# Second scan stage rewritten on all five engines: full-width step operations, GpSimd's states moved to 1, 5, 7, ..., 15

## What was changed

The stage m1 gets functions of its own on every engine (scan_m1, scan_loads_m1); m2 keeps the old ones. GpSimd takes states 1, 5, 7, 9, 11, 13, 15, so that in window k of its loop it makes the term of pair k+2 and then the product of pair k; VectorE takes state 3. The two small PSUM banks become one two-bank tile (pp), through which all projections, the scale, the step size and the output projection of m1 pass in turn. Step size, evictions and the residual run full width, in half as many instructions. TensorE's loop goes by pairs: in each window a spread, one other projection, and the sum of the pair two windows back. The output projection and residual of an item come two items later. The z projection reads its second half from the shifted rows in partitions 64 to 127. Output weights get a tile of their own (wout). The diff, cut to its core:

```diff
+POOL_1 = (1, 5, 7, 9, 11, 13, 15)
+DVE_1 = tuple(s for s in range(NS) if s not in POOL_1)
...
+            def scan_loads_m1(ph):
...
+                LOAD_AT = {0: 2, 1: 3, 3: 4, 4: 5, 5: 6}
+                def body(q, first, left):
+                    if first:
+                        shifted(q)
+                        load_rates(q)
+                        save(q)
+                        shifted(q + 1)
+                        load_b1(q, 0)
+                        load_b1(q, 1)
+                        load_c1(q, 0)
+                    for w in range(NS // 2):
+                        if w + 1 < NS // 2:
+                            load_c1(q, w + 1)
+                        elif left > 0:
+                            load_c1(q + 1, 0)
+                        if w in LOAD_AT:
+                            load_b1(q, LOAD_AT[w])
+                        if w == 5 and left > 0:
+                            save(q + 1)
+                        if w == 6 and left > 0:
+                            load_b1(q + 1, 0)
+                        if w == 7 and left > 0:
+                            load_b1(q + 1, 1)
+                        if w == 0 and left > 0 and not first:
+                            shifted(q + 1)
+                        if w == 1:
+                            load_out(q)
+                        if w == 2 and left > 1:
+                            load_weights(q + 2)
+                        if w == 4 and left > 0:
+                            load_rates(q + 1)
...
+            def scan_m1(ph):
...
+                def body(q, first, left):
+                    if first:
+                        block_in(q)
+                        block_in(q + 1)
+                        input_term(q, 0)
+                    for k in range(NS // 2):
+                        if k == 0 and not first and left > 0:
+                            block_in(q + 1)
+                        if k < 6:
+                            input_term(q, k + 1)
+                        if k == 7 and left > 0:
+                            input_term(q + 1, 0)
+                        product(q, k)
...
+            def scan_m1(ph):
...
+                def scale_out(m):
+                    wait(act, ph.xp, m.n)
+                    act.wait_ge(ph.sc_mm, m.n + 1)
+                    nc.scalar.activation(rstd, pp_flat[0:C, :], ACT.Ln, bias=eps_c[0:C, :]).then_inc(ph.sc_ev, 1)
+                    act.wait_ge(ph.sc_ev, m.n + 1)
+                    nc.scalar.activation(rstd, rstd, ACT.Exp, scale=-0.5).then_inc(ph.rstd, 1)
+                def silus(m):
+                    act.preload_act_table_set(SILU)
+                    act.wait_ge(ph.x_ev, 2 * m.n + 2)
+                    wait(act, ph.du, m.n - 1)
+                    nc.scalar.activation(us[m.par][:, 0, :], raw[:, 0, :], ACT.Silu).then_inc(ph.us, 1)
+                    wait(act, ph.yz, m.n - 1)
+                    nc.scalar.activation(us[m.par][:, 1, :], raw[:, 1, :], ACT.Silu).then_inc(ph.us, 1)
+                    act.preload_act_table_set(LN_EXP)
+                def dt_out(m):
+                    bias = wpre[m.par][:, ph.col["dt_b"]:ph.col["dt_b"] + 1]
+                    act.wait_ge(ph.dt_mm, m.n + 1)
+                    act.wait_ge(ph.us, 2 * m.n + 2)
+                    nc.scalar.activation(absx, pp_flat, ACT.Abs, bias=bias)
+                    nc.scalar.activation(relu, pp_flat, ACT.Relu, bias=bias).then_inc(ph.dt_ev, 1)
...
+                def front(m, w):
+                    if w == 2:
+                        z_out(m)
+                    if w == 3:
+                        x_out(m, 0)
+                    if w == 4:
+                        x_out(m, 1)
+                        silus(m)
+                        dt_out(m)
+                    if w == 5:
+                        exp_part(m)
+                        bc_out(m)
+                        square_part(m)
+                    if w == 6:
+                        log_part(m)
+                def body(q, first, left):
+                    if first:
+                        for m in (q, q + 1):
+                            square_in(m)
+                            scale_out(m)
+                        for w in range(NS // 2):
+                            front(q, w)
+                        dt_copy(q)
+                        decay_sb(q, 0)
+                    for w in range(NS // 2):
+                        if w != 1:
+                            decay_ps(q, 2 * w + 1)
+                        if w < 7:
+                            decay_sb(q, 2 * w + 2)
+                        if w == 0:
+                            decay_sb(q, 3)
+                        if w == 0 and not first and left > 0:
+                            scale_out(q + 1)
+                        if left > 0:
+                            front(q + 1, w)
+                        if w == 1 and left > 1:
+                            square_in(q + 2)
+                    if left > 0:
+                        dt_copy(q + 1)
+                        decay_sb(q + 1, 0)
...
+            def scan_m1(ph):
...
+                def sum_pair(q, k):
+                    pe.wait_ge(ph.prod, NS // 2 * q.n + k + 1)
+                    for h in range(2):
+                        for j in range(2):
+                            i = nc.tensor.matmul(ypsum[:, h, :], ident[:], prod[RING_OF[q.par][k]][:, j, HALVES[h]],
+                                                 start=False, stop=(k == NS // 2 - 1 and j == 1))
+                    i.then_inc(ph.ysum, 1)
...
+                def project_z(m, scales, residuals):
+                    w, x = wpre[m.par], xp[m.par]
+                    pe.wait_ge(ph.xp, m.n + 1)
+                    pe.wait_ge((ph.wpre0, ph.wpre1)[m.par], 16 * (m.half + 1))
+                    pe.wait_ge((ph.shift0, ph.shift1)[m.par], 16 * (m.half + 1))
+                    pe.wait_ge(ph.sc_ev, scales)
+                    pe.wait_ge(ph.post_ev, up + residuals)
+                    for h in range(2):
+                        rows_h = HALF[h]
+                        i = nc.tensor.matmul(pp[:, h, :], w[rows_h, W_Z:W_Z + DI], x[rows_h, 4 + h + h * HL:4 + h + (h + 1) * HL],
+                                             start=True, stop=True)
+                    i.then_inc(ph.z_mm, 1)
...
+                def project_out(m, fronts, scales):
+                    pe.wait_ge(ph.yz, m.n + 1)
+                    pe.wait_ge((ph.wout0, ph.wout1)[m.par], 16 * (m.half + 1))
+                    pe.wait_ge(ph.dtu, fronts)
+                    pe.wait_ge(ph.dt, fronts)
+                    pe.wait_ge(ph.sc_ev, scales)
+                    pe.wait_ge(ph.post_ev, up + m.n)
+                    for h in range(2):
+                        i = nc.tensor.matmul(pp[0:C, h, :], wout[m.par][:, :], y1[:, HALVES[h]], start=True, stop=True)
+                    i.then_inc(ph.post_mm, 1)
+                def body(q, first, left):
+                    second = q.k is None and q.c == 1
+                    if first:
+                        scale(q, 0)
+                        scale(q + 1, 0)
+                        project_z(q, 2, 0)
+                        for h in range(2):
+                            project_x(q, h)
+                        project_dt(q)
+                        project_bc(q)
+                        spread_b(q, 0)
+                    for w in range(NS // 2):
+                        if w < 7:
+                            spread_b(q, 2 * w + 2)
+                        elif left > 0:
+                            spread_b(q + 1, 0)
+                        if w == 0:
+                            if not first and not second:
+                                project_out(q + -2, (q + 1).n, (q + 2).n if left > 0 else ph.items)
+                            spread_b(q, 3)
+                        if w == 2:
+                            skip_term(q)
+                        if left > 0:
+                            if w == 3:
+                                project_x(q + 1, 0)
+                                project_x(q + 1, 1)
+                            if w == 4:
+                                project_dt(q + 1)
+                            if w == 5:
+                                project_bc(q + 1)
+                        if w >= 2:
+                            sum_pair(q, w - 2)
+                        elif not first:
+                            sum_pair(q + -1, w + 6)
+                        if w == 1 and left > 0:
+                            project_z(q + 1, (q + 2).n, 0 if first or second else q.n - 1)
+                        if w == 7 and left > 1:
+                            scale(q + 2, (q + 2).n)
+                    if left == 0:
+                        for k in (6, 7):
+                            sum_pair(q, k)
+                        project_out(q + -1, ph.items, ph.items)
+                        project_out(q, ph.items, ph.items)
...
+            def scan_m1(ph):
...
+                def step_size(m, j):
```

(230 more changed lines are left out.)

63 lines of the change are left out of this document (53 added, 10 removed).

## The program it belongs to

```python
def mamba_mixer(x, in_w, cw, cb, xp_w, dt_w, dt_b, A_log, Dp, out_w):
    xz = x @ in_w
    u, z = jnp.split(xz, 2, axis=-1)                  # 128 channels each
    uc = silu(causal_conv4(u, cw) + cb)
    x_dbl = uc @ xp_w
    dt_r, Bm, Cm = split(x_dbl)                       # 16, 16, 16
    dt = softplus(dt_r @ dt_w + dt_b)
    A = -exp(A_log)                                   # 128 x 16
    # for each of 16 states s:  h = exp(dt * A[:, s]) * h + (dt * uc) * Bm[s];  y += h * Cm[s]
    y = selective_scan(uc, dt, A, Bm, Cm, Dp)         # + uc * Dp
    return (y * silu(z)) @ out_w
# residual += mamba_mixer(rmsnorm(residual))
```

## The kernel as it stood

| What | Value |
| --- | --- |
| Median of 3 runs | 4685.09 us (4684.74 to 4687.41) |
| Profiled execution: time, span | 4684.63 us, 4682.8 us |
| Granted TensorE clock, mean of the span | 0.938 |
| Busy share of the span: PE, DVE, ACT, POOL | 88%, 81%, 52%, 75% |
| 2000 to 2600 us (all m1): busy PE, DVE, ACT, POOL | 545.80, 534.27, 351.13, 533.11 of 600 us |
| One table load of ScalarE in m1 | 1.28 us |
| One Silu, one decay of ScalarE in m1 | 1.06 us, 1.12 us |
| Eight identity matmul records (one pair's sum) in m1 | 3.70 us |

### Its profile

How to read it: one execution, slowest core, us unless ns; L and a number is a source line. 1 busy time by engine, 2 the same in 40 slices (tenths; PEclk the granted TensorE clock), 3 DMA queues, 4 the chain that set the end, 5 groups by cost and what they waited for, 6 DMA issues and landing times. The chain is left out here.

```text
span 4682.8 us, 40849 instructions
## 1 busy us (share of the span) xinstructions
PE 4121.8 (88%) x10016; PEld 1443.2 (31%) x10016; DVE 3772.8 (81%) x2998; ACT 2457.8 (52%) x2772; POOL 3502.6 (75%) x1079
## 2 busy tenths in 40 slices
PE   3899898998699999999999999999999999997888
PEld 1333333332233333333333333333333333332222
DVE  4888888886288888888888888888888888893555
ACT  2444444442455556555555555655555555544665
POOL 2888788885288888888988888888888888980000
PEclk8999999997599999999999999999999999997999
DMA  5555555554255655555555555555555555552222
GB/s 157 202 196 202 204 201 196 194 196 138 75 204 208 217 209 207 209 214 213 207 212 210 207 209 209 204 208 214 209 210 208 208 207 216 209 197 84 91 94 89
DMA packets 184767, 882.86 MB, mean 189 GB/s; under 512 B 24112, under 2 KB 32688, under 8 KB 118672
## 3 DMA queue, kind: packets, MB, share of 16 engines
q1 hardware_dynamic: 184720, 882.31, 52.4%
HBM read 845.87 MB, written 17.50 MB: 184 GB/s over the span
## 5 line engine op out<-in xcount | busy, mean ns | idle before, releaser
L595 POOL TENSOR_TENSOR prod<-hst,c_sb 128x2048 f32<-128x2048 f32 x512 | 2314.7, 4521 | 372.3 <-PE psum L987 238.0
L987 PE MATMUL psum<-prod,ident 128*128 128x512 f32 x4096 | 1985.0, 627 | 3.4 <-POOL prod L595 3.4
L1298 DVE TENSOR_TENSOR_SCAN hst<-dA,psum 128x1024 f32<-128x1024 f32 x576 | 1316.2, 2285 | 72.4 <-DVE psum L1277 49.0
L987 PEld LDWEIGHTS psum<-prod,ident 128*128 128x128 f32 x4096 | 784.3, 199 | 1183.4 <-issue 1103.5
L587 POOL TENSOR_TENSOR dbu<-dtu,dbu 128x1024 f32<-128x1024 f32 x448 | 1056.7, 2359 | 119.3 <-DVE dtu L1329 114.5
L1298 DVE TENSOR_TENSOR_SCAN hst<-psum,dbu 128x1024 f32<-128x1024 f32 x448 | 1019.2, 2275 | 13.6 <-POOL dbu L587 13.3
L1277 DVE TENSOR_TENSOR psum<-dtu,psum 128x1024 f32<-128x1024 f32 x576 | 701.6, 1218 | 230.9 <-PE psum L969 230.9
L1005 PE MATMUL psum<-xin,wpre 128*128 128x512 f32 (+1 forms) x960 | 521.0, 653 | 55.9 <-DMA wpre<-w_m 23.6
L699 ACT ACTIVATE psum<-dt,wpost 128x1024 f32<-128x1024 f32 x336 | 375.3, 1117 | 314.9 <-DVE hst L1298 314.0
L685 ACT ACTIVATE dA<-dt,wpost 128x1024 f32<-128x1024 f32 x432 | 491.2, 1137 | 8.5 <-ACT dt L788 8.4
L969 PE MATMUL psum<-rows,ident 32*128 32x512 f32 x1152 | 345.8, 678 | 149.2 <-DVE hst L1298 149.1
(11 more groups left out here) (159 smaller groups left out, 3341.3 us busy)
## 6 DMA issues: line engine op xcount, KB each, us to landing
c_sb<-bc_scratch SPq DMA_DIRECT2D x512, 1024.0 KB, 4.6
dbu<-bc_scratch SPq DMA_DIRECT2D x448, 512.0 KB, 5.4
gsp<-g_scratch SPq DMA_DIRECT2D x64, 512.0 KB, 3.7
xin<-xin SPq DMA_DIRECT2D x64, 255.8 KB, 5.2
wpre<-w_m SPq DMA_DIRECT2D x48, 322.0 KB, 4.9
wpre<-w_m SPq DMA_DIRECT2D x16, 386.0 KB, 5.0
wpost<-v_m SPq DMA_DIRECT2D x48, 104.0 KB, 4.4
bc_scratch<-rows SPq DMA_DIRECT2D x32, 128.0 KB, 2.5
```

Of the source, the lines that this page charges most:

```text
L595: nc.gpsimd.tensor_tensor(prod[RING_OF[q.par][k]][:], hst[RING_OF[q.par][k]][:], c_sb[k % 2][:], ALU.mult).then_inc(ph.prod, 1)
L987: i = nc.tensor.matmul(ypsum[:, h, :], ident[:], prod[RING_OF[q.par][k]][:, j, h * HL:(h + 1) * HL], start=False, stop=(k == NS // 2 - 1 a ...
L1298: nc.vector.tensor_tensor_scan(hst[RING_OF[q.par][s // 2]][:, s % 2, :], decay, term, 0.0, ALU.mult, ALU.add).then_inc(ph.scan, 1)
```

## Timing with the edit

New time over old: 1.1379, so slower.

The changed kernel takes 5331.35 us (median of 4 runs, 5326.2 to 5336.02) against 4684.91 us before: 1.1379 times as long, 95% interval 1.1364 to 1.1395. It is 646.4 us slower.

The account below looks back on a forecast made before the run. The prediction took engines' waits for one another, not one engine's load, as the bound: per item 61.5 - 0.8 - 5.4 + 4.0 + 0.9, about 60.2 us, saving about 62 us over 48 items. It forecast 4623 us, 8 times in 10 between 4540 and 4715.

Parts of the forecast that it names:

- GpSimd's own work: GpSimd in m1, per item: 8 products, 7 terms and one block, about 55 us, left as it is by the change.
- The forecast's walk through the new order: m1's new order: new waits at the residual, state 10 and state 11, estimated at 4 us per item.
- The forecast that an item falls by 1.3 to 60.2 us and 48 items save 62 us: m1 item: 61.5 - 0.8 - 5.4 + 4.0 + 0.9, about 60.2 us; 48 items save about 62 us.
- Three old waits of VectorE: VectorE per item: spread rows 2.2 us, pair sums behind y 1.7, step size's square 1.5; all should go, 5.4 us.
- New waits: Per item: about 1 us at the residual, 1.5 at state 10's spread, 1.5 at state 11's decay; 4 us, estimated.
- Work was to fall by 0.8 us: Per item: five full-width step operations replace ten, the residual's two become one; about 0.8 us less work.
- VectorE's waits on its own results: Per item: 0.9 us added, estimated, for waits on its own longer operations and for handoffs.
- The strongest case that the forecast gave for a slower kernel: Window 3's conv projection starts a serial chain with ScalarE's decays: item 62.6 us, kernel about 4738; slower by over 0.2%: 0.29.

## Afterwards

### Why the prediction was wrong

**The main cause.** GpSimd works on one item (one image in one layer; the stage has 48) in eight windows. In most of them it makes an input term, for which a DMA loads a row of B, and then a product, for which another loads C. In three windows of each item, the changed kernel issues the row in the very window that uses it, and behind a load of C that waits for GpSimd's own last product. So each of the three loads started only when the term already needed it, and GpSimd stood idle 5.9 to 6.3 us each time in the item that was read. The kernel before made its terms ahead of the ready product too; but it queued each row one window earlier, and ahead of the load of C. With the rows put ahead of C in the queue and nothing else the kernel took 4667.76 us in place of 5331.35; with these three loads a window earlier, but still behind C, it took 4671.56 us; and with the loads as late as ever but GpSimd's product ahead of the term in these three windows, 4669.27 us. With the three loads moved back behind C in the kernel before, that took 5261.72 us in place of 4686.07.

**The step that failed: the arrival of GpSimd's rows was put at nothing.** The forecast counted GpSimd's own work, about 55 us per item, as left as it is by the change, let its terms come one pair earlier, and had no term for the rows that they need. The work did stay: 3496.1 us over the kernel against 3502.6. But it could no longer start when GpSimd reached it. The forecast's walk through the new order followed VectorE, ScalarE and TensorE and gave the loads no time. The diff showed both halves: rows 4 to 6 (of 0 to 6) are loaded in windows 3 to 5, in which GpSimd uses them, and the load of C with its wait for a product stands ahead of them. The missing term: GpSimd now waits 20.7 us per item (826.2 us over 40 items), of which 19.6 us for the DMA, in the item that was read 18.2 of them at the three late rows and 1.5 at the next item's first row; before, it waited 7.0 us. The difference, 13.7 us, is within 0.2 us of what an item grew by, from 61.5 to 75.0 us. These 13.5 us times 48 are 648 us, and the kernel is 646 us slower.

**The forecast that an item falls by 1.3 to 60.2 us and 48 items save 62 us** also failed, by a smaller error, seen once the loads come in time. With the loads one window earlier an item takes 61.45 us and the kernel 4671.56 us, 14.5 us less than the kernel before and not 62. Of the forecast terms, read from that run's trace per item:

- Three old waits of VectorE were to go, 5.4 us: the one for the pair sums behind y and the one for the step size's square went; the one for spread rows of B did not go, but came at other states.
- New waits were put at 4.0 us, 1.0 at the residual, 1.5 for the spread at state 10, 1.5 for the decay at state 11. Measured 5.6 us: 1.7 at the residual (70.6 / 42.3), 2.5 for spread rows (107.8 / 42.3), 1.4 for decays (58.4 / 42.3). The places were right (of the 2.5 us, 2.2 lie at state 10), two of the sizes too small.
- Work was to fall by 0.8 us. VectorE's busy time from 2000 to 2600 us was 534.27 of 600 us before and 530.44 here; that is 0.5 us per item.
- VectorE's waits on its own results rose from 1.1 to 1.4 us (46.3 / 43.9 and 60.1 / 42.3); the forecast had 0.9 us more for that and handoffs.

With 5.6 us of new waits for 5.4 us of old, 0.4 us more of waits on own results and 0.5 us less work, the item stays where it was, within 0.1 us. The 14.5 us arose for the most part ahead of the first item's products: GpSimd's first product of m1 starts at 1264.5 us, before at 1277.6, and the last one at 4191.7 us, before at 4213.5. The first gated product of the last stage starts 20.4 us earlier (4249.2, before 4269.6), the last one only 13.1 us (4663.1, before 4676.2), so some 7 us are given back there. Why the start of m1 is shorter and the last stage longer was not tried.

**The strongest case that the forecast gave for a slower kernel** was a serial chain of conv projection, Silu, step size and next item, at 62.6 us per item. The direction came true, the way did not: the chain is whole in the three runs that mend the loads or the order around them, and there an item takes 61.4 to 61.5 us per item.

**TensorE's granted clock** was 0.96 to 0.97 of full speed in m1 before and 0.85 to 0.86 after. It followed from the late loads: moving them a window earlier alone brought it to 0.94, and putting them late in the kernel before took that to 0.88 to 0.89. It is not the main cause: GpSimd waited for TensorE only 1.0 us per item in the changed kernel (40.0 us in 40 items). Why 0.94 and not 0.97 came back was not tried. What the lower clock looks like in the changed kernel, TensorE's matmuls for one pair (start, duration, idle before):

```profile
3021.05 3.60 PE L1430 MATMUL psum<-prod,ident 128*128 128x512 f32 x8
...
3032.84 6.26 PE L1430 MATMUL psum<-prod,ident 128*128 128x512 f32 x8 [7.14 <-POOL prod L751]
```

The same eight records take 3.60 us in a busy stretch and 6.26 us after 7.14 us of waiting for GpSimd's product. From 3021 to 3048 us the granted clock is 0.69 on average, of its two levels 1.2 and 2.4 GHz (0.5 and 1). The Trainium skill, "TensorE: Matmul & The Clock Gate", part 1, has the clock set by how busy the engine has lately been; the two rows agree.

### What to carry to other kernels

When a change moves a load or the operation that needs it, find the load, and read what stands ahead of it in its queue: a wait on the consumer's own previous result makes the latency serial, once per use. Here exchanging two entries of the queue took the kernel from 5331.35 to 4667.76 us. In a walk through a new schedule, give the DMA queue a line of its own, with its waits and its landing time, and check each row's issue against its use. On a page, equal operation times, falling shares of all engines, and idle time put down to a DMA ahead of a small group point to a late load, to be tried before clock or bandwidth.

### What the runs showed of the hardware

The loads themselves took as long as before, though three rows of B in each item now waited in the queue until the load of C ahead of them was issued. The issues of the changed kernel from 1600 to 4600 us, 1 MB for each pair of rows of C and 512 KB for each row of B: KB each, median us from issue to landing.

```profile
c_sb<-bc_scratch SPq DMA_DIRECT2D x320, 1024.0 KB, 4.6
dbu<-bc_scratch SPq DMA_DIRECT2D x280, 512.0 KB, 5.4
```

Before, from 1400 to 4100 us, the medians are 4.6 and 5.3 us. The DMA busy share in m1 is 0.46, and before it was 0.57 with landing times as short, so no crowding shows. The price was the time of one load at a bad place: in the item that was read, the row's load was issued 0.43 us behind the load of C, and 0.43 + 5.4 us, an estimate from these two numbers, is near the 5.9 to 6.3 us of each wait.
